# Graph network kernel: 98 node groups in place of 100, selection tables as bytes, layer norm's scalings folded into other operations

**Profile.** How to read it: one execution, slowest core, us unless ns; L and a number is a source line. 1 busy time by engine, 2 the same in 40 slices (tenths; PEclk the granted TensorE clock), 3 DMA queues, 4 the chain that set the end, 5 groups by cost and what they waited for, 6 DMA issues and landing times.

```text
span 7573.7 us, 167362 instructions
## 1 busy us (share of the span) xinstructions
PE 5564.0 (73%) x44512; PEld 5209.2 (69%) x44513; DVE 5889.1 (78%) x10729; ACT 4088.9 (54%) x7485; POOL 4670.2 (62%) x4327
## 2 busy tenths in 40 slices
PE   6640002998999979977756666667997997997887
PEld 4110002998888969977756666667997997997777
DVE  7988686555999955579966777776997997997988
ACT  3000275444888844434433333334997997995444
POOL 3788203775544157666637777764775775775772
PEclk9975556999999989999987666777998998998999
DMA  2015366775777667778852333334775775775776
GB/s 64 1 51 199 119 211 198 227 226 188 237 231 230 218 186 227 227 222 268 266 166 74 88 89 84 88 86 154 223 221 174 224 223 171 223 224 175 232 228 190
DMA packets 678742, 1350.02 MB, mean 178 GB/s; under 512 B 138154, under 2 KB 139586, under 8 KB 678534
## 3 DMA queue, kind: packets, MB, share of 16 engines
q1 hardware_dynamic: 540550, 1218.34, 46.6%
q0 software_dynamic: 137984, 129.13, 10.1%
HBM read 926.70 MB, written 420.26 MB: 178 GB/s over the span
## 4 chain that ended last, share of the span: by engine, by line
DVE 27%; POOL 24%; issue 16%; PE 16%; DMA 7%; ACT 7%; DVEq 1%; ACTq 1%; SPq 0%; POOLq 0%
POOL ring L630 12%; PE pC L1510 11%; POOL sorted_d L637 7%; DVE var L1205 5%; DMA ring<-table,src_row 5%; POOL ring L619 4%; DVE z L1222 3%; PE pB L1529 3%; ACT tnew L757 2%; DVE xc L1279 2%; DVE xc L1280 2%; DMA sel<-sel_d 2%; ACT hh L750 2%; DVE z L1226 2%; DVE mean L1258 2%
## 5 line engine op out<-in xcount | busy, mean ns | idle before, releaser
L619 POOL DMA_INDIRECT ring<-table,src_row x3136 | 3169.9, 1011 | 2204.2 <-DMA table<-tnew 951.8
L1510 PE MATMUL pC<-ring,sel 128*128 x25600 | 3053.6, 278 | 1013.8 <-DMA ring<-table,src_row 691.0
L1510 PEld LDWEIGHTS pC<-ring,sel 128*128 128x128 f32 x25600 | 2952.1, 194 | 1146.5 <-issue 1131.5
L735 ACT CAST sel<-sel 128x2048 f32<-128x2048 bf16 x800 | 1513.4, 1892 | 465.2 <-DMA sel<-sel_d 302.4
L1213 DVE TENSOR_TENSOR asum<-pC,own 128x512 f32<-128x512 f32 x800 | 553.3, 692 | 681.2 <-PE pC L1510 650.8
L779 ACT ACTIVATE sq<-xc 128x512 f32<-128x512 f32 x400 | 250.4, 626 | 1076.7 <-DVE xc L1261 1076.7
L763 ACT COPY aT<-pA 128x512 f32<-128x512 f32 x800 | 455.8, 570 | 599.1 <-PE pA L1519 599.0
L637 POOL DMA_INDIRECT sorted_d<-asum,aT x392 | 567.9, 1449 | 234.5 <-issue 128.3
L1222 DVE TENSOR_TENSOR z<-pB,dinv 128x512 f32<-128x512 f32 x800 | 547.9, 685 | 172.8 <-PE pB L1529 165.6
L630 POOL DMA_INDIRECT ring<-table,src_key x392 | 470.1, 1199 | 228.7 <-issue 119.2
L757 ACT ACTIVATE tnew<-xc,dinv 128x64 f32<-128x64 f32 x2400 | 605.1, 334 | 8.9 <-DVE xc L1281 1.6
(11 more groups left out here) (226 smaller groups left out, 7789.7 us busy)
## 6 DMA issues: line engine op xcount, KB each, us to landing
sel<-sel_d SPq DMA_DIRECT2D x800, 512.0 KB
table<-tnew SPq DMA_DIRECT2D x900, 256.0 KB, 2.9
own<-table SPq DMA_DIRECT2D x800, 256.0 KB
xres<-xnew SPq DMA_DIRECT2D x300, 256.0 KB
xt<-xres SPq DMA_DIRECT2D x300, 256.0 KB
sel_d<-sel SPq DMA_DIRECT2D x100, 512.0 KB, 2.7
xt<-in_x SPq DMA_DIRECT2D x200, 256.0 KB
ring<-table,src_row POOLq DMA_INDIRECT x3136
```

The costliest lines, as they stand in the source:

```text
L619: pool.indirect_dma_start(ring[:, (b % RB) * U + j, :], None, table[k - 1], bass.IndirectOffsetOnAxis(ap=row["src"][:, b * U + j:b * U + j ...
L735: nc.scalar.copy(sel32[:, q % 2].rearrange("p k n -> p (k n)"), sel[:, q].rearrange("p k n -> p (k n)")).then_inc(s["f_sel"], 1)
L1510: ins = nc.tensor.matmul(pC[q % 2][:, j * D:j * D + width], sel32[:, q % 2, 2 * j + e, :], columns[:, bass.ds(spot[2 * j + e], width)], st ...
```

**Starting point.**

| what | value |
|---|---|
| time, median of 3 runs | 7581.83 us (7574.43 to 7594.92) |
| the profiled execution: its time, its span | 7575.47 us, 7573.7 us |
| busy share of the span | DVE 78%, PE 73%, PEld 69%, POOL 62%, ACT 54% |
| mean granted clock of TensorE | 0.876 of full speed |
| moved by DMA | 1350.02 MB, mean 178 GB/s |
| building of the selection tables on DVE (L989, x100) | 516.8 to 778.2 us |
| widening of a table on ACT (L735) | x800, 1513.4 us, 1892 ns each |
| first layer norm pass, tnew written by DVE | 872.8 to about 1237 us |
| attention, 4375 to 4500 us | POOL busy 99.80 of 125 us, DVE 91.88 |
| last pass, 7125 to 7250 us | DVE busy 114.75 of 125 us, PE 103.06 |

**Task.**

```python
h = relu(layernorm(x))
x = x + L0(h)     # two gcn_conv with relu, residual, sigmoid gate on concat([h, h0])
h = relu(layernorm(x))
x = x + L1(h)     # two gcn_conv with relu
h = relu(layernorm(x))
x = x + L2(h)     # attention over edges: q.k per head, exp, normalised per source node
h = relu(layernorm(x))
x = x + L3(h)     # four rounds of gcn_conv + layernorm * gamma + beta

def gcn_conv(x, W, b):            # row = src, col = dst, with self loops
    h = x @ W
    return segment_sum(norm[:, None] * h[src], dst) + b
def layernorm(x):                 # over the 64 features, eps = 1e-5
    return (x - mean(x)) / sqrt(var(x) + eps)
```

**Patch.** It does three things. The number of groups becomes 98 (rounded up to an even number, no longer to a multiple of four), and the waits that counted a quarter of the groups for each buffer count the groups of that buffer. The selection tables hold bytes in place of bf16; DVE writes bytes, the transfers move them as pairs, half as many bytes a table, and ACT widens them from bytes to f32. In the layer norm the small operation that divides the sum by 64 goes: the centred value is computed as 64 x - sum in one scalar_tensor_tensor. And the small operation that divides the sum of squares by 64 and adds epsilon goes: the square root on ACT takes a scale of 1/64 and epsilon as its bias, which is 64 x 64 times larger where the centred value is 64 times larger.

```diff
-NG += -NG % 4
+NG += NG % 2
...
-        sel_d = nc.dram_tensor("sel_d", [NG, P, 2 * GB * P], BF16).ap()
+        sel_d = nc.dram_tensor("sel_d", [NG, P, GB * P], BF16).ap()
...
-        sel = sb("sel", [P, S4, 2 * GB, P], BF16)
+        sel_room = sb("sel_room", [P, S4 * 2 * GB * P], BF16)
+        sel_pairs = sel_room[:, 0:S4 * GB * P].rearrange("p (a c) -> p a c", a=S4)
+        sel = sel_room[:, 0:S4 * GB * P].bitcast(U8).rearrange("p (a k n) -> p a k n", a=S4, n=P)
+        eps = sb("eps", [P, 2])
...
+        def turns(q):
+            return len(range(q, NG, S4))
         def landed(eng, sems, kinds, k, m, u, turn, each=1, lag=0):
-            eng.wait_ge(sems[u], 16 * (each * (turn - lag // S4 + 1) + NG // S4 * sum(dmas(j, kinds) for j in range(k))))
+            eng.wait_ge(sems[u], 16 * (each * (turn - lag // S4 + 1) + turns(u) * sum(dmas(j, kinds) for j in range(k))))
...
-                    sp.dma_start(sel_d[bass.ds(h * 2 + u, 1)].rearrange("a p c -> p (a c)"), sel[:, u].rearrange("p k n -> p (k n)")).then_inc(sel_out[u], 16)
+                    sp.dma_start(sel_d[bass.ds(h * 2 + u, 1)].rearrange("a p c -> p (a c)"), sel_pairs[:, u]).then_inc(sel_out[u], 16)
...
-                            pool.wait_ge(st_t[q], 16 * (NG // S4) * k)
+                            pool.wait_ge(st_t[q], 16 * turns(q) * k)
...
                 if live and k in LN_RELU + ROUNDS:
                     after(act, "f_var", k, m)
-                    nc.scalar.activation(std[:, q, :], var[:, q, :], ACT.Sqrt).then_inc(s["f_std"], 1)
+                    floor = eps[:, 0:1] if k in LN_RELU else eps[:, 1:2]
+                    nc.scalar.activation(std[:, q, :], var[:, q, :], ACT.Sqrt, bias=floor, scale=1.0 / D).then_inc(s["f_std"], 1)
...
+            nc.vector.memset(eps[:, 0:1], 1e-5 * D * D)
+            nc.vector.memset(eps[:, 1:2], 1e-5)
...
-                    link = linker("chr", k, m, 1)
-                    link(nc.vector.tensor_reduce(var[:, q, :], b3(sq[:, q % 2, :]), AX_X, ALU.add))
-                    nc.vector.tensor_scalar(var[:, q, :], var[:, q, :], 1.0 / D, 1e-5, ALU.mult, ALU.add).then_inc(s["f_var"], 1)
+                    nc.vector.tensor_reduce(var[:, q, :], b3(sq[:, q % 2, :]), AX_X, ALU.add).then_inc(s["f_var"], 1)
...
                     link(nc.vector.tensor_reduce(mean[:, q, :], xn, AX_X, ALU.add))
-                    link(nc.vector.tensor_scalar(mean[:, q, :], mean[:, q, :], 1.0 / D, None, ALU.mult))
                     after(dve, "f_out", k, m, S4)
-                    nc.vector.tensor_tensor(b3(xc[:, q, :]), xn, spread(mean[:, q, :]), ALU.subtract).then_inc(s["f_sqin"], 1)
+                    nc.vector.scalar_tensor_tensor(b3(xc[:, q, :]), xn, float(D), spread(mean[:, q, :]), ALU.mult, ALU.subtract).then_inc(s["f_sqin"], 1)
```

More of the change, by code:

```diff
@@ L11 @@
 I32 = mybir.dt.int32
+U8 = mybir.dt.uint8
 P = 128
@@ L197, in gnn_kernel @@
         above = counts[:, 0:NT * GB].bitcast(I32)
-        split = sel[:].rearrange("p a k n -> p (a k n)")[0:NG, 0:NT * 2 * GB].rearrange("p (t h s) -> p t h s", h=2, s=GB)
+        split = sel_room[0:NG, 0:NT * 2 * GB].rearrange("p (t h s) -> p t h s", h=2, s=GB)
         group_all = flat2(z).bitcast(BF16)[0:NG, :].rearrange("p (u e) -> p u e", u=2)
@@ L218, in gnn_kernel @@
                  "f_sel f_agg f_add f_trans f_evac f_mm f_z f_sqin f_sq f_var f_std f_pre f_x f_out "
-                 "f_cat f_gtr f_gev f_gmm f_gin f_gate chz chx chr chn sel_made go const_in iota mask oh_ready oh_used deg_done root_done norm_done zero_ready zero_out zero_pay f_h0  "
+                 "f_cat f_gtr f_gev f_gmm f_gin f_gate chz chx chn sel_made go const_in iota mask oh_ready oh_used deg_done root_done norm_done zero_ready zero_out zero_pay f_h0  "
                  "chain dchain sq_ready std_ready "
@@ L478, in fast_loads @@
                         after(sp, "f_sel", k, m, S4)
-                        sp.dma_start(sel[:, q].rearrange("p k n -> p (k n)"), sel_d[m:m + 1].rearrange("a p c -> p (a c)") if isinstance(m, int) else sel_d[bass.ds(m, 1)].rearrange("a p c -> p (a c)")).then_inc(sel_in[q], 16)
+                        sp.dma_start(sel_pairs[:, q], sel_d[m:m + 1].rearrange("a p c -> p (a c)") if isinstance(m, int) else sel_d[bass.ds(m, 1)].rearrange("a p c -> p (a c)")).then_inc(sel_in[q], 16)
                         after(sp, "f_add", k, m, S4)
@@ L509, in pass_stored @@
                 for q in range(S4):
-                    eng.wait_ge(sems[q], 16 * (NG // S4) * sum(dmas(j, kinds) for j in range(k + 1)))
+                    eng.wait_ge(sems[q], 16 * turns(q) * sum(dmas(j, kinds) for j in range(k + 1)))
             sp.wait_ge(s["flag_ready"], 1)
@@ L526, in _ @@
                         for q in range(S4):
-                            sp.wait_ge(st_h[q], 16 * (NG // S4))
+                            sp.wait_ge(st_h[q], 16 * turns(q))
             with sp.Else():
@@ L1190, in _ @@
             Z_LINKS = {CONV_A: 2, CONV_B: 2, CONV_GATE: 2, CONV_RES: 2, ATT_RES: 2, ROUND_A: 1, ROUND_B: 1, ROUND_C: 1, LAST: 1}
-            X_LINKS = {k: 3 if k == CONV_GATE else 2 for k in LN_RELU}
+            X_LINKS = {k: 2 if k == CONV_GATE else 1 for k in LN_RELU}
             N_LINKS = {k: 2 for k in LN_RELU} | {CONV_RES: 1} | {k: 3 for k in ROUNDS} | {LAST: 4}
@@ L1194, in _ @@
                       "chx": lambda k: NG * sum(X_LINKS.get(j, 0) for j in range(k)),
-                      "chr": lambda k: NG * sum(1 for j in range(k) if j in LN_RELU + ROUNDS),
                       "chn": lambda k: NG * sum(N_LINKS.get(j, 0) for j in range(k))}
```

**After the run.** Run time went down by 4.6%.

The kernel after takes 7235.47 us (median; 7225.18 to 7248.59) against 7581.83 us: the ratio is 0.9542, with a 95% interval of 0.9521 to 0.9563, 346 us less. That lies in the predicted range, 20 us from the predicted time. The profiled execution has a span of 7223.4 us against 7573.7. DMA moves 1094.33 MB in place of 1350.02. DVE's busy time falls by 345 us (5889.1 to 5543.9), PE's by 153.

The account below looks back on a forecast made before the run. DVE bounds the residual and gate passes, PE close behind in gate; all engines fill rounds; POOL paces attention. Groups 120, layer norm 190 and bytes 30 us sum to 340, cut to 325: 7255 us, between 7180 and 7390.

Parts of the forecast that it names:

- waits that surface: Whole kernel: the summed gain of 340 us was cut to 325 us for waits expected to appear.
- Two groups fewer, 120 us, in the drain behind the last gather: Each pass: two fewer of 100 groups, mostly in the drain; 10 us per plain or round pass, some 120 in all.
- DVE sets the pace of the gate and residual pass, and the two small operations with their gaps cost 0.65 us a group, about 60 us in each: Gate and residual passes: dropping two small DVE operations saves some 0.65 us a group, about 60 us in each pass.
- The first pass gains 60 us: First pass: dropping both small layer norm operations saves about 60 us, at some 0.65 us a group where DVE sets the pace.
- The last pass gains 30 us from the fold: Last pass: it loses only one of the two small layer norm operations, a gain of 30 us.
- no pass waits mainly for the table loads: All passes: later table loads are halved, but no pass waits mainly for them; no gain counted.
- The table building gives on 30 us: Table building: it loses 39 us of store waits and two 2.3 us operations; scatters on POOL give on about 30 us.
- Rounds and attention gain nothing from the fold, as other engines hold them: Rounds and attention: removing the small layer norm operations gains nothing, because engines other than DVE hold these passes.
- The strongest way to a slower end, ACT widening bytes at half the pace of bf16, at a price of 700 us: Widening on ACT: at twice 1.89 us, about 1.8 us more per group of four passes, about 7950 us; slower 0.05.
- Plain convolutions look the same as a round: Plain convolutions: like a round, with PE, ACT and DVE at 116 to 120 of 125 us and POOL's time filled.

**Why the prediction was right, and which of its terms were not.**

The predicted 7255 us was the time before less three terms: 120 us for the two groups, 190 for the layer norm and 30 for the bytes, with 15 taken off for waits that surface. Measured was 7235.47 us, 346 us less than before. Direction and sum were good, the split was not, and that the sum came out so close is in part luck. For the fold the prediction set the first pass 40 us too high and put the attention and the rounds at nothing, where they gave 32 and 20 us; for the bytes it was 38 us too low: 68 us alone.

The main cause of the gain is the folded layer norm (the fold), worth 177 us inside the change: with groups and bytes alone the kernel took 7411.97 us. In the profiled executions of these two kernels it lies in the gate pass (51 us), the residual pass (50), the attention (32), the first pass and rounds 1 to 3 (20 each) and the last pass (10). Then come the two groups, 124 us alone, and the bytes, 68 us alone. With the fold's 110 us alone the three add up to 302 us; the other 44 are not beyond the intervals of these numbers taken together. Clear of them is that the fold gave 67 us more inside the change than alone. In the profiled executions that surplus is 81 us: 46 of it lie in round 1, and 11 to 12 each in the residual pass, the attention and the last pass.

- *Two groups fewer, 120 us, in the drain behind the last gather* (the time from there to the next pass): right in size and place. With 98 groups alone the kernel took 7459.46 us against 7583.77; in the gate pass the time from first to last gather stayed at 728 us and the drain fell from 167.6 to 151.2 us. Only the last pass did not gain (+2.2).
- *DVE sets the pace of the gate and residual pass, and the two small operations with their gaps cost 0.65 us a group, about 60 us in each*: right for the gate pass, with the size a little large. Over groups 15 to 75 its period went from 8.55 to 7.99 us, with the fold alone as in the whole change, and the pass lost 51.4 us with the fold alone. In the residual pass the term failed halfway: the fold alone gave 38.7 us. Its period fell from 6.42 to 6.03 us with the variance's half of the fold alone (scale and epsilon in the square root), to 6.02 with both halves, and to 5.92 in the whole change, so the second operation brought next to nothing there. Another limit had taken over: the chain that ended last ran through DVE's operations before (8.5 to 11.1% each for six of them, from 3400 to 3750 us), and after the change through the gathers on POOL and their landings (41% from 3200 to 3550 us, DVE's large operations 4% each). The prediction had named no such limit for this pass.
- *The first pass gains 60 us*: the step that failed is to read it as bound by DVE's operations. Its pace is set by a loop of DVE and ACT (sum of squares, square root, eight products, square, and again); only the scaled variance was a member, the scaled mean was beside it. With the variance's half of the fold alone the pass lost 18.7 us, with both 20.0.
- *The last pass gains 30 us from the fold*, and *no pass waits mainly for the table loads*: both failed, and nearly cancelled. The last pass is a loop through SP's queue, where the table load stands behind a load and a store that wait for an earlier group's end; from 7000 to 7400 us ACT waited 165.5 us for tables. The fold alone gave it nothing (+2.6 us); the bytes alone gave 34.9.
- *The table building gives on 30 us*: right. With bytes alone the prologue ended 33.3 us earlier.
- *Rounds and attention gain nothing from the fold, as other engines hold them*: the step left out that DVE's operations hold POOL. An indirect transfer that starts while DVE runs an operation with two inputs from SBUF takes until some 0.82 us after that operation's end. In the attention before, 86 of the 784 gathers began in the centring (the subtraction of the mean), and 83 of them took over 1.0 us:

```profile
4406.85 0.69 DVE L1261 TENSOR_TENSOR xc<-xnew,mean 128x512 f32<-128x512 f32 x1
```
```profile
4405.56 1.05 POOL L630 DMA_INDIRECT ring<-table,dst_key  x1 [0.30 <-issue]
4406.92 1.44 POOL L630 DMA_INDIRECT ring<-table,src_key  x1 [0.30 <-issue]
```

  After the change 45 began there, and 31 took over 1.0 us. Often the centring now falls between two starts:

```profile
4208.58 0.69 DVE L1268 SCALAR_TENSOR_TENSOR xc<-xnew,mean 128x512 f32<-128x512 f32 x1
```
```profile
4207.91 0.94 POOL L638 DMA_INDIRECT ring<-table,dst_key  x1 [0.30 <-issue]
4209.16 0.94 POOL L638 DMA_INDIRECT ring<-table,src_key  x1 [0.30 <-issue]
```

  (the second starts in its last 0.11 us). The mean gather of the attention fell from 1.184 to 1.133 us, which is 40 us over 784 gathers, and the time from first to last gather fell by 39. With 18 us less in the drain the pass lost 57.3 us, where some 13 to 17 were forecast for the groups; 26.7 came with the groups alone, 20.0 with the fold alone. It is the moment and not the kind of operation: in the gate pass after the change a gather that starts in the same scalar_tensor_tensor is held as well:

```profile
2112.03 0.69 DVE L1268 SCALAR_TENSOR_TENSOR xc<-xnew,mean 128x512 f32<-128x512 f32 x1
```
```profile
2112.10 1.44 POOL L627 DMA_INDIRECT ring<-table,src_row  x1 [1.50 <-PE pC L1517]
```

  In the rounds a shifted phase (the point in a group's DVE operations at which its gathers start) went the other way: the fold alone made round 1 slower by 26.3 us. Its mean gather took 1.078 us against 1.017, which is 24 us over 392 gathers, and the time from first to last gather grew by 24. Reading the bias, gamma and beta of the rounds from PSUM, so that these operations have one input from SBUF, brought the mean gather to 0.959 us and the kernel from 7473.71 to 7422.61 us. The Trainium skill says, in "SBUF — State Buffer", section "Who interferes with whom", that a DVE instruction with two SBUF inputs contends with a GpSimd instruction that reads SBUF. The trace agrees for these transfers: 1.33 to 1.44 us against 0.94.
- *The strongest way to a slower end, ACT widening bytes at half the pace of bf16, at a price of 700 us*: it did not come. A table of bytes is widened in 1888 ns, as one of bf16. The price was also too high by the rows that it was taken from: in the gate pass ACT was idle 1.3 us of each 8.5 us group, so 1.89 us more would have added 0.6 us and not 1.8, and 1.6 us in a round; an estimate from these rows is some 520 us.
- *Plain convolutions look the same as a round*: they do not, though no term of the sum rested on it. From 1500 to 1625 us, in the first of them, PE was busy 121 of 125 us, but DVE 66 and ACT 57.

Left open: which phase a pass falls into. In the kernel after, round 3 took 575.4 us and round 2, the same program, 559.0, with mean gathers of 1.050 and 1.005 us. More than half of what the fold gives inside the change beyond what it gives alone lies in round 1 (19.6 us less inside the change, 26.3 us more alone), but what sets the phase at a pass's start was not tried.

**What to carry to other kernels.**

Price the removal of an operation by the loop that it is a member of, not by its engine's busy share: in the first pass DVE was busy 109 of 125 us, and two operations less gave 20 us and not the 60 forecast, because the loop ran through ACT. Then ask which engine is next: in the residual pass one operation less gave 33.1 us and two gave 38.7, as the gathers became the limit. In a queue that issues in order, a load that stands behind a store waiting for an earlier group's end is on the loop, and half its bytes are worth time although DMA is not full: 34.9 us in the last pass here, where DMA was busy 0.75 of the time. Where GpSimd issues indirect transfers, keep one operand of DVE's operations beside it in PSUM where a bank is free, or expect some tens of microseconds to come and go with the moment at which the transfers start; in four passes here it was worth 51 us.

**What was not expected of the hardware.**

- An indirect transfer on POOL takes 0.94 us, and 1.3 to 1.4 us when it starts in a 0.69 us DVE operation with two inputs from SBUF, be it a tensor_tensor or a scalar_tensor_tensor; beside the 2.28 us comparison that builds a table it took up to 3.05 us. With one of the two inputs in PSUM it takes 0.94 us. The moment of the start decides sharply: in the traces of the eight kernels, of the gathers that began while one such 0.69 us operation ran alone, all of over 6,500 that began 0.06 to 0.5 us into it ended 0.81 to 0.84 us after its end, and none of the 235 that began less than 0.04 us into it was held.
- The square root of a 128x8 tile on ACT takes 0.30 us with its bias from an SBUF tile and 0.21 us without (300 ns against 208 at the median). The Trainium skill, in "ScalarE: Activation LUTs", section "What ACT_TABLE_LOAD costs", puts some 93 ns on each such operand; the trace agrees. In the first pass this 0.09 us stands on the loop and takes back part of what the fold gives there.
